# A two-layer decoder: four unrolled batches with a fixed step order per engine, and attention operands in two 64-row halves

## The edit

The loop is gone: each engine gets the steps of all four batches in an order of its own, planned stage by stage with assumed durations (`stages`, `SETTLE`). X, XT and Z exist four times; the attention buffers (QS, KM, VA, ...) exist twice, and a batch's half of the network claims one set. In q and k each head has 24 rows (three terms of 8 features) in a quadrant of 32; two heads share a 64-row tile, of which the maxima use 56 rows and the scores 58, with two rows for the shift. q, k and the transposed maxima are written to DRAM and read back into that form. In the linear layer q and k stay on the core, the causal mask is added by a matmul, and ScalarE applies Relu; the running state is one product for each bank. ScalarE also does the layernorm's last step and the copies of v; the value biases are folded into the output bias.

```diff
-        if kind in ("q", "k"):       # projections: q three times, by group of heads
-            if kind == "q" and step[2] != LIN:
-                rows, w = slice(0, ROWS), WQ[step[2]][:, step[3], :]
+                if kind in ("q", "k"):
+                        w = WQ[layer][:, :] if kind == "q" else w_k(layer)
+                    mm(bank[:, :], w, XT[s][:, :], start=True, stop=True).then_inc(sems["bank_full"], 1)
...
+                if n == 3:
+                    sp.wait_ge(*passed(step, 2))
...
+                    for term, part in enumerate((hi, hi, lo) if kind == "q" else (hi, lo, hi)):
+                        sp.dma_start(dram[:, term, :, 0:width], part.bitcast(F32)).then_inc(here, 16)
+                if n == 4:
+                    sp.wait_ge(*arrived(step, 3))
...
+                    for j in range(J):
+                        r = slice(QUAD * j, QUAD * j + TERM_ROWS)
+                        dst = QS[c][r, :, :] if kind == "q" else KM[c][r, :, j % TILE, 0:width]
+                        sp.dma_start(dst.bitcast(F32), heads[j, :, :, 0:width]).then_inc(here, 16)
...
+                if kind == "shift":      # SyncE
+                    b = step[3]
+                    if n == 2:
+                        sp.wait_ge(*passed(step, 1))
+                        sp.dma_start(ND[c][b], NT[:, b, :].bitcast(F32)).then_inc(here, 16)
+                    else:
+                        sp.wait_ge(*arrived(step, 2))
+                        rows = ND[c][b].rearrange("(i e u) t -> i e u t", i=TILES, e=TILE)
+                        for i in range(TILES):
+                            r = slice(TILE_ROWS * i + MAX_ROWS, TILE_ROWS * i + USED)
+                            sp.dma_start(QS[c][r, b::2, :].bitcast(F32), rows[i]).then_inc(here, 16)
...
+        def tile_rows(j, n):
+
+            at = j // TILE * TILE_ROWS
+            return slice(at, at + n)
...
-                        q = QS[s][0:ROWS, g, qt * P:qt * P + P]
-                        if layer == SELF:
-                            ins = mm(bank[:, :], q, KM[s][0:ROWS, g, j, :], start=True, stop=True)
+                    if layer == SELF:
+                        r = tile_rows(at, MAX_ROWS)
+                        ins = mm(bank[:, :], QS[c][r, g, t], KM[c][r, g, at % TILE, :], start=True, stop=True)
...
-                        done(pe, it, "shift_split", ("split", *step[1:]))
-                        for qt in range(TT):
-                            ins = mm(bank[:, qt * P:qt * P + P], NMP[s][GROUPS.index(step[3]) % 2][:, qt, :],
-                                     identr[:, :], start=True, stop=True)
+                    for qt in range(TT):
+                        ins = nc.tensor.transpose(bank[0:2 * J, qt * P:qt * P + P], NEG[c][:, b, qt, :],
+                                                  ident)
...
-                        for a in range(2):
-                            ins = mm(SC[place][:, a, :], KM[s][:, g, 2 * half + a, kt * P:kt * P + P], QS[s][:, g, :],
-                                     start=True, stop=True)
+                    for a, j in enumerate(heads_of(half)):
+                        r = tile_rows(j, USED)
+                        ins = mm(place[:, a, :], KM[c][r, g, half, kt * P:kt * P + P], QS[c][r, g, :], start=True,
+                                 stop=True)
...
+                    for u in range(2):   # lin_scores: mask, then scores
+                        mm(place[:, u, :].rearrange("p (j t) -> p j t", j=J), identr[:, :], over(laterr[:, :], J),
+                           start=True, stop=False, skip_group_check=True)
+                    for j in range(J):
+                        for u in range(2):
+                            r = slice(QUAD * (2 * u + b), QUAD * (2 * u + b) + QUAD)
+                            ins = mm(place[:, u, j * P:j * P + P], KF[r, j, t], flat(Z[s])[r, t],
+                                     start=False, stop=True, skip_group_check=True)
...
+                    if kind == "lin_scores":   # ScalarE
+                        nc.scalar.activation(PR[:, slot, 0:2, :], place[:, :, :], ACT.Relu).then_inc(sems["probs"], 1)
...
-                        for tt in range(TT):       # VectorE
-                            ins = nc.vector.tensor_scalar(X[s][:, tt, :], Z[s][:, tt, :], MV[s][:, tt, 0:1],
-                                                          RST[s][:, tt:tt + 1], ALU.subtract, ALU.mult)
+                    for tt in range(TT):         # ScalarE
+                        ins = nc.scalar.activation(X[s][:, tt, :], Z[s][:, tt, :], ACT.Identity,
+                                                   bias=NMR[s][:, tt:tt + 1], scale=RST[s][:, tt:tt + 1])
...
-            with pe.Fori(0, PAIRS) as it:
-                for step in STEPS:
+            for step, n in ORDER["pe"]:
```

More of the change, by code:

```diff
@@ L32 @@
 H, DH = 16, 8
-G, J = 4, 4
+NG, J = 4, 4
 TT = T // P
-SPLIT = 32
-ROWS = 3 * SPLIT
+TERMS = 3
+QUAD = 32
+TERM_ROWS = TERMS * DH
+TILE = 2
+TILE_ROWS = TILE * QUAD
+MAX_ROWS = TILE_ROWS - QUAD + TERM_ROWS
+USED = MAX_ROWS + TILE
+TILES = J // TILE
 VW = 32
 HALF = VW // 2
+VT_STRIDE = H * VW + VW
+G, SPLIT, ROWS = 1, D, D
 GROUPS = (0, 2, 1, 3)
@@ L79, with heads_of, slot_of, max_steps @@
 CONST_AT, CONST = constants()
[L82 to L92, removed]
-        if layer == SELF:
[L94 to L99, removed]
+def heads_of(part):
+    return [TILE * tile + part for tile in range(TILES)]
+def slot_of(j):
+    return j % TILE * TILES + j // TILE
+MAX_ORDER = [j for part in range(TILE) for j in heads_of(part)]
+def max_steps(s, layer, g):
+    if layer == SELF:
+        return [("max", s, layer, g, qt, j) for qt in range(TT) for j in MAX_ORDER]
+    return [("max", s, layer, g, qt, tile) for qt in range(TT) for tile in range(TILES)]
+def score_steps(s, layer, b):
+    if layer == LIN:
+        return [("lin_scores", s, layer, b, c) for c in range(TT)]
+    if layer == SELF:
+        return [("scores", s, layer, g, kt, half) for g in (b, b + 2) for kt in range(TT) for half in range(2)]
+    return [("xscores", s, layer, g, part) for g in (b, b + 2) for part in range(3)]
 def unit_of(step):
@@ L106, in unit_of, with bank_id, last_unit, block_of @@
             "lin_scores": ("lin_values", s, layer, g, step[4])}[kind]
[L109 to L157, removed]
+def bank_id(step):
+    return step[1], step[2], step[3] % 2
+def last_unit(s, layer, b):
+    return unit_of(score_steps(s, layer, b)[-1])
+def block_of(layer):
+    return 0 if layer < FFN0 else 1
+def is_cross(layer):
+    return layer in CROSS
 def stages(step):
@@ L176, in stages @@
[L176 to L199, removed]
@@ new lines, in stages @@
+    if kind == "v":
+        return [("pe", .95), ("act", .55)]
+    if kind == "vx":
+        return [("pe", .4), ("act", 1.1)]
+    if kind == "state":
+        return [("pe", 1.6), ("dve", 1.)]
+    if kind == "max":
+        return [("pe", .24), ("dve", .6)] if layer == SELF else [("pe", .17), ("dve", .4)]
+    if kind == "shift":
+        return [("pe", .46), ("act", .5), ("put", .36), ("get", .7)]
+    if kind == "scores":
+        return [("pe", .3), ("act", .92)]
+    if kind == "xscores":
+        return [("pe", .3), ("act", .92 if step[4] < 2 else .5)]
@@ new lines, in stages, with last_read @@
+    if kind == "bias":
+        return [("pool", 1.28)]
+    raise ValueError(kind)
+ENGINE_OF = {"put": "sp", "get": "sp"}
+SETTLE = {"pe": .25, "act": .17, "dve": .14, "pool": .12, "sp": .1, "put": 2.4, "get": 2.6}
+SCORES_KINDS = ("scores", "xscores", "lin_scores")
+VALUES_KINDS = ("values", "xvalues", "lin_values")
+LAST_READ = {"xt": 1, "turn": 1, "q": 2, "k": 2, "kx": 2, "ktok": 1, "v": 1, "vx": 1, "state": 1, "max": 1, "shift": 1,
+             "norm": 1, "y": 1}
+def last_read(step):
+    if step[0] == "prep":
+        return len(stages(step)) - 1
+    return 3 if step[0] in ("q", "k") and step[2] == LIN else LAST_READ[step[0]]
@@ new lines, in chain_steps @@
+def chain_steps(s):
+    out = []
+    for layer in range(FFN1 + 1):
+        out.append(("xt", s, layer))
+        if layer in BIASED:
+            out.append(("bias", s, layer))
+        if layer in (LIN, SELF):
+            out += [(n, s, layer) for n in ("k", "q", "v")]
+        if layer == LIN:
+            out += [(n, s, layer) for n in ("planes", "ktok", "state")]
+        if layer in CROSS:
+            out += [(n, s, layer) for n in ("kx", "vx", "q")]
+        if layer in ATTN:
+            out += [("shift", s, layer, b) for b in range(2)] if layer != LIN else []
+            out += [("norm", s, layer, b) for b in range(2)] + [("turn", s, layer)]
+        out += [("y", s, layer), ("ln", s, layer)]
+    return out + [("store", s)]
@@ new lines, with length @@
+class Plan:
+    pass
+def plan():
+    loose, lines = all_steps()
+    every = loose + [x for line in lines for x in line]
+    before = {b: a for line in lines for a, b in zip(line, line[1:])}
+    parts = {x: stages(x) for x in every}
+    users = {}
+    for x in every:
```

(270 more changed lines are left out.)

1447 lines of the change are left out of this document (672 added, 775 removed).

## The computation

```python
x = _layernorm(x + _L0_attn_ref(x, ...))        # causal linear attention, q and k through elu + 1
x = _layernorm(x + _L0_xattn_ref(x, ctx, ...))  # softmax attention on 154 context tokens
x = _layernorm(x + _L0_ffn_ref(x, ...))         # x @ (+-1 weights) * scale + bias, clipped to +-100
x = _layernorm(x + _L1_attn_ref(x, ...))        # softmax self attention, 512 x 512 per head
x = _layernorm(x + _L1_xattn_ref(x, ctx, ...))  # softmax attention on the context again
x = _layernorm(x + _L1_ffn_ref(x, ...))         # real(ifft(fft(x) @ w)) + bias, one 128 x 128 matrix
```

## Baseline

| | |
|---|---|
| time, median of 3 | 797.58 us |
| span of the profiled execution | 797.2 us |
| TensorE busy | 674.7 us (85%) |
| VectorE busy | 534.7 us (67%) |
| ScalarE busy | 326.1 us (41%) |
| GpSimd busy | 66.0 us (8%) |
| share of TensorE in the chain that ended last | 62%, with 15% issue, 8% VectorE, 7% DMA |
| moved by DMA | 27.09 MB |

### Profiler output for the unedited kernel

The page is one execution under the profiler, slowest core; times in us unless marked ns, Lnnn a source line. Parts: engine busy times, 40 slices in busy tenths (PEclk is TensorE's granted clock), DMA queues, the critical chain, the costliest instruction groups (busy, mean ns, idle before and its releaser), DMA issues.

```text
span 797.2 us, 12528 instructions
## 1 busy us (share of the span) xinstructions
PE 674.7 (85%) x3644; PEld 384.8 (48%) x3644; DVE 534.7 (67%) x1396; ACT 326.1 (41%) x426; POOL 66.0 (8%) x67
## 2 busy tenths in 40 slices
PE   2439999996999999998635699999879999999982
PEld 1225775453545455545323367555435455545442
DVE  6433588676797887768516247777588879867763
ACT  0110014553256666754313001454415656586350
POOL 6000011001000001011110001110100000010111
PEclk9755899999599999999857569999968999999995
DMA  6655000001103000000013610000030110000000
GB/s 176 133 131 106 11 12 21 1 1 46 21 1 67 1 9 13 13 10 1 14 51 93 132 40 22 21 1 1 5 62 1 36 31 1 21 1 22 0 1 27
DMA packets 23638, 27.09 MB, mean 34 GB/s; under 512 B 3728, under 2 KB 15504, under 8 KB 23312
## 3 DMA queue, kind: packets, MB, share of 16 engines
q1 hardware_dynamic: 18768, 23.82, 13.3%
q10 hardware_dynamic: 4800, 2.41, 1.1%
HBM read 15.52 MB, written 8.60 MB: 30 GB/s over the span
## 4 chain that ended last, share of the span: by engine, by line
PE 62%; issue 15%; DVE 8%; DMA 7%; SPq 3%; ACT 2%; POOL 2%; DVEq 0%; ACTq 0%; POOLq 0%
PE BANK L1148 9%; PE OTP L1181 8%; PE SC L1167 8%; PE SC L1112 5%; PE BANK L1074 4%; PE BANK L1150 4%; PE OTP L1134 3%; DVE NEG L978 3%; PE OTP L1130 3%; PE BANK L1157 2%; PE OTP L1212 2%; PE OTP L1208 2%; DMA QD<-SM 2%; PE BANK L1232 2%; PE BANK L1099 2%
## 5 line engine op out<-in xcount | busy, mean ns | idle before, releaser
L978 DVE TENSOR_REDUCE NEG<-BANK 128x2 f32<-128x308 f32 (+1 forms) x512 | 264.3, 577 | 45.3 <-PE BANK L1148 24.9
L809 ACT ACTIVATE PR<-SC 128x1024 f32<-128x1024 f32 x128 | 125.2, 1022 | 63.3 <-PE SC L1167 62.5
L1148 PE MATMUL BANK<-KM,QS 96*128 96x512 f32 x256 | 106.4, 486 | 8.7 <-DMA KM<-KD 6.0
L1167 PE MATMUL SC<-QS,KM 128*128 128x512 f32 x256 | 84.6, 421 | 0.0
L1150 PE MATMUL BANK<-KM,QS 96*128 96x308 f32 x256 | 75.7, 356 | 9.1 <-DVE QS L908 3.8
L1148 PEld LDWEIGHTS BANK<-KM,QS 96*128 96x128 f32 x256 | 49.3, 207 | 70.7 <-DVE NEG L978 51.5
L819 ACT ACTIVATE PR<-SC 128x1024 f32<-128x1024 f32 x64 | 62.4, 1022 | 28.7 <-PE SC L1195 28.7
L1150 PEld LDWEIGHTS BANK<-KM,QS 96*128 96x128 f32 x256 | 44.8, 188 | 49.3 <-DVE NEG L978 19.6
L1181 PE MATMUL OTP<-PR,VA 128*32 128x512 f32 x512 | 67.9, 605 | 0.0
L965 DVE TENSOR_TENSOR PR<-SC,C 128x512 f32<-128x512 f32 x64 | 40.5, 685 | 39.1 <-PE SC L1112 39.0
L1112 PE MATMUL SC<-QS,KM 96*128 96x128 f32 x256 | 43.0, 333 | 19.0 <-DMA QS<-QD 19.0
(11 more groups left out here) (116 smaller groups left out, 823.6 us busy)
## 6 DMA issues: line engine op xcount, KB each, us to landing
KM<-KD SPq DMA_DIRECT2D x96, 64.0 KB
QS<-QD SPq DMA_DIRECT2D x12, 256.0 KB, 3.9
KM<-PR SPq DMA_DIRECT2D x8, 256.0 KB, 5.4
KD<-Z SPq DMA_DIRECT2D x8, 256.0 KB, 2.0
KD<-O SPq DMA_DIRECT2D x8, 256.0 KB, 2.3
QD<-SM SPq DMA_DIRECT2D x8, 256.0 KB, 5.0
KM<-KD SPq DMA_DIRECT2D x96, 19.2 KB
X<-in_x_dram ACTq DMA_DIRECT2D x4, 256.0 KB, 4.1
```

Source lines behind the costliest of these rows:

```text
L809: nc.scalar.activation(PR[:, unit % 2, 2 * half:2 * half + 2, :], SC[place][:, :, :], ACT.Exp, scale=SCALE).then_inc(sems["probs"], 1)
L978: nc.vector.tensor_reduce(dst, src, AX.X, ALU.max, negate=True).then_inc(sems["dve_freed"], 1)
L1148: ins = mm(bank[:, :], q, KM[s][0:ROWS, g, j, :], start=True, stop=True)
L1167: ins = mm(SC[place][:, a, :], KM[s][:, g, 2 * half + a, kt * P:kt * P + P], QS[s][:, g, :], start=True, stop=True)
```

## Measured

Slower: a run takes 4.8% more time than it did.

The changed kernel takes 837.26 us (median of four runs, 829.02 to 842.06) against 797.25 us: the ratio is 1.0477, with a 95% interval of 1.0417 to 1.0536. It is slower by about 5%, where 625 us was forecast. The profiled execution spans 839.8 us.

What follows compares the result with a forecast made beforehand. The prediction took TensorE to bound the kernel in its steady stretches, with waits outside them. TensorE's busy time of 550 us plus 75 us idle gave 625 us, between 570 and 690, with chance 0.95 of faster.

Steps and rivals of the forecast that it cites:

- TensorE's 675 us becomes about 550: Whole kernel: TensorE's busy time falls through about 40 us from score pairs and about 80 us from other steady work.
- the third group of savings: TensorE: unreplicated q projections, transposed shifts and one state product per bank save about 80 us by their busy times.
- A pair takes some 0.25 us side by side: Softmax attention: score matmuls on two 64-row halves take 0.25 us, not 0.47; 128 self and 64 cross pairs save about 40.
- 75 us of idle time: TensorE's waits within the fixed order, as VectorE and ScalarE each stall it: 75 us, against 122 before.
- the seam: The 60 us between the two halves: unrolling starts the next batch while the last one's layers end, removing 28 idle us.
- the trip of the shifts: Part of the losing case: the shifts' trip through DRAM is waited for; no size of its own was given.
- neither of them binds: VectorE, falling from 535 to about 385 us, and ScalarE, rising from 326 to about 370, do not bind.
- The way to the other side: Losing case, about 820 us: fixed orders misfit durations, shifts' DRAM trip is waited for, gaps hold TensorE's clock near 0.59.

## Looking back

### Why the forecast was wrong

**The main cause of the slower time: 64-row tiles.** With the maxima and the scores contracted over all 128 rows, and the unrolled order left as it is, the kernel took 804.3 us instead of 837.3; the kernel before takes 797 to 799. So 33 of the 40 us by which the change is slower come with the half tiles. In the changed kernel TensorE's mean granted clock is 0.785; with full rows it is 0.875, and it was 0.887 before. To see what was lost, TensorE's busy time is split into work (busy time times granted clock, in us at full clock) and the rest, which is lost to the lower level of the clock, 1.2 in place of 2.4 GHz. The half tiles do save work (544 us against 589 with full rows), but 156 us are lost to the lower level against 78. That is 78 - 45 = 33 us, with 140 us of idle time in both. The three parts add up to the span, so this is an account of the difference and no second proof of it.

**The step that failed: "TensorE's 675 us becomes about 550".** The forecast took 125 us off TensorE's busy time and left the clock as it was, without giving a reason, though the change cuts the rows of the very matmuls that fill the longest stretches, from 96 to 56. Busy time came out at 700. Before, 675 us were 615 of work and 60 of low clock; now they are 544 and 156. So the work fell by 71 us and not by 125, and the low clock took 96 us more and not the same. These 54 and 96 us are 150 of the 215 us between 625 and 840; the idle time below is the other 65. That 544 lies close to 550 is chance, since the 550 had the low clock in it.

The rows of TensorE show where the busy time went. The 512 maxima, which were to stay as they were, took 106.4 + 75.7 = 182 us before and take 130.5 + 100.0 = 231 now. The clock granted over them, weighted by their durations, fell from 0.93 to 0.59. Masking linear attention's scores by a matmul was priced at nothing on TensorE: these scores took 43.0 us, and now 38.0 and 23.5 for the mask. The products with v in softmax attention, whose shapes stayed, grew from 136 to 165 us. Score pairs gave 23 us of the 40 that were counted on (125 to 102 us). Only the third group of savings, the q projections, shifts and state products, came out near its size: 73 us of 80.

**"A pair takes some 0.25 us side by side" was right.** At full clock, behind a maximum, the chain shows 0.23 us for a pair; it was 0.47. This gain is real, and it was given back twice. The first way is the clock. The second is a change of shape between matmuls: when only the maxima of the old kernel were cut from 96 to 56 rows, the chain showed 0.19 us more at every change between maxima and scores, and the kernel went from 798 to 896 us, with 51 us more work and 49 us more low clock. The Trainium skill, TensorEngine Tiling (Array Packing), section Tiling Modes, says that a change of the tiling mode, not of the tile alone, drains TensorE; the trace agrees, with 0.19 us. The changed order puts maxima and scores of one shape side by side, but products with v and projections have other shapes: 500 changes in all, against 328 before and 362 with full rows.

**"75 us of idle time" was half of what came.** It is 140 us, and it hardly moves between the variants of the changed kernel (127 to 146). Unrolling did remove the seam and most of the start. New waits took their place. TensorE's waits in the changed kernel, as waited for, us in total, times, longest:

```profile
PE BANK L1218 <- issue: 30.6, 8, 5.4
PE BANK L1215 <- DMA QS<-QD: 21.4, 3, 8.1
PE OTP L1268 <- ACT PR L930: 18.4, 25, 3.2
PE BANK L1111 <- ACT X L943: 11.7, 8, 5.8
```

The first two are 52 us ahead of the first maxima of a layer, eight times in cross attention and three times in self attention: q now goes through DRAM in all three softmax layers. For the first batch VectorE ends q's low part at 82.2 us, and the first maximum starts at 93.55, 11.3 us later; the chain there shows the last of it as a wait with no releaser in the profile:

```profile
86.71 2.05 PE BANK L1305 x8
88.76 4.79 issue
93.55 0.61 PE BANK L1218
```

That this wait is q's trip is a reading: in all eight cross-attention layers the first maximum starts 10.9 to 12.7 us after VectorE's last part of q. Planning the orders with durations read from the traces, this trip's among them, gave 15 us back, 13 of them idle time. The forecast priced the trip of the shifts as a way to lose, and did not price that of q at all.

**Three engines that take turns.** VectorE fell from 67% to 45% of the span, and none of that became time; ScalarE, which took work on, went from 41% to 44%. Maxima of one batch fill whole stretches: in 200 to 240 us VectorE is busy for 33 us and ScalarE for 7. The kernel before reached 297 of 320 us on TensorE with 236 on VectorE. The sum of busy times said that neither of them binds; in such stretches VectorE does: where TensorE has nothing but maxima, from 210.22 to 222.90 us, VectorE is busy for all of the 12.68 us.

**The way to the other side was named, with 820 us, for another reason.** It had three parts and no sum behind the 820. One was that the fixed orders would not fit the real durations: planning them anew gave 15 us. The DRAM trip of the shifts was hardly waited for: the list of TensorE's waits has no wait for it. And TensorE's gaps were to hold its clock down: with full rows the gaps are as long (140 us) and the clock is 0.875. So the direction of this way came true, by 64-row tiles, which it did not name. Nor was it only that TensorE has too little to do beside VectorE: every maxima matmul issued twice lifted the clock from 0.785 to 0.817 only, and the time to 864 us.

**What stays open.** Why the clock falls over the half tiles. Full rows raised it in two runs, but stretches of maxima alone stay at 0.66 to 0.69 with full rows too, two such stretches over 96 rows of the kernel before stood at 0.56 and 0.55, and 512 full-row matmuls of constants, put one ahead of each maximum, lowered the mean to 0.670 and took the time to 1260 us. So neither the rows nor the busy time tell the clock by themselves. The cost of the half tiles is split only in part between the clock and the changes of shape: with the maxima alone over all rows there were more changes (574 against 500), and still 24 of the 33 us came back; the other 9 are not split. Both full-row runs also scale the exponent, so that other values pass through the same instructions. No variant without q's trip was run, so its 52 us of waits are read from the trace, not tested; and no variant of the order that mixes maxima and scores of different batches was tried.

### What to carry to other kernels

Before halving the rows of a matmul to run two side by side, look at the granted clock in the stretches that it fills, and count how often its neighbours have another shape: here a pair went from 0.47 to 0.23 us, and the half tiles still cost the kernel 33 us. When a sum of busy times is scaled, split TensorE's into work and clock first, and give the clock a reason of its own; here it was 96 of the 215 us that the forecast missed. And a smaller total on each engine is worth nothing where they take turns: check in the busiest stretch which one ends last.

### What the runs showed of the hardware

- In stretches with nothing but maxima on TensorE, at VectorE's pace, the mean granted clock was 0.55 over 56 rows, also with every maximum issued twice, and 0.66 to 0.69 with full rows, with equal columns and count. In 200 to 240 us, mostly maxima of self attention, it was 0.54 over 56 rows, and 0.79 with maxima and scores over 128 rows, busy 39 and 38 us of it. The Trainium skill, TensorE: Matmul & The Clock Gate, section Part 1, has the clock follow how busy TensorE has been; TensorE's busy time in the profile, 39 of 40 us at 0.54, does not tell it here.
- A change between a 64-row and a 128-row matmul cost 0.19 us at full clock. With full-row matmuls of constants placed between 56-row ones there were 1,449 changes of shape, a mean clock of 0.670, and a time of 1260 us.
- Two 58-row matmuls on the two halves of the array, into two banks, take 0.23 us together, as long as one of them over all rows.
